# Five expert stages in place of four, and later stages placed by when the tiles end

### What does this kernel compute?

```python
x = x + mamba(layernorm(x))        # selective scan: d_inner 256, 16 states, along the 1024 tokens of a batch
x = x + ffn(layernorm(x))          # 8 experts of 336, the best 2 of each token, softmax weights
x = x + linear_attention(layernorm(x))   # decayed running sums of k*v and k along the tokens, gate, output
# last layer: 8 experts of 512, the best 1 of each token, capacity 256 tokens an expert
tokens = layer_norm(x)
out = tokens_before_norm + weight * expert_out[top1, slot]   # of the layer-normalised input
```

### Which lines change?

The expert layer runs for the parts (0,1), (2,3), (4), (5,6), (7): 23, 23, 15, 23 and 15 tiles, 99 in place of 92 (a single part needs up to 15). The steps are now worked out in lists. A stage's tiles begin 6 steps after its scatter or right after the tiles of the stage before; a part's attention begins one step after its combine, at least 11 steps after the part's before; the last layer's part follows 19 steps after in place of 22, its dispatch one step sooner.

| step of | before | after |
|---|---|---|
| scan, all parts | 15 to 142 | 15 to 142 |
| tiles | 74-96, 106-128, 138-160, 170-192 | 74-96, 106-128, 129-143, 154-176, 177-191 |
| gather of parts 4 to 7 | 166, 172, 198, 204 | 149, 182, 188, 197 |
| attention of parts 0 to 7 | 108, 124, 140, 156, 172, 188, 204, 215 | 108, 119, 140, 151, 162, 188, 199, 210 |
| router of the last layer, part 7 | 237 | 229 |
| number of steps | 257 | 242 |

```diff
-    D_F, D_E, D_C, D_G = 18, 29, 93, 115
-    TILE0 = 14
-    TILE_AT = [TILE0 + p for p in range(NTL)]
-    GATHER_AT = [OUTS_AT[NG - 1] + 4, OUTS_AT[NG - 1] + 10]
+    UNITS = [(0, 1), (2, 3), (4,), (5, 6), (7,)]
+    NTL = [(2 * H * len(unit) + E * (TR - 1)) // TR for unit in UNITS]
+    for unit, ntl in zip(UNITS, NTL):
+        ROUTED.append(scan_at(unit[-1]) + D_F + 11)
+        first_tile = ROUTED[-1] + NT * len(unit) + 6
+        if TILE_STEP:
+            first_tile = max(first_tile, TILE_STEP[-1] + 1)
+        OUTS_STEP += [first_tile + min(m + GRP, ntl) - 1 + 2 for m in range(0, ntl, GRP)]
+        TILE_STEP += [first_tile + m for m in range(ntl)]
+        for m, b in enumerate(unit):
+            GATHER_STEP[b] = OUTS_STEP[-1] + 4 + 6 * m
+            COMBINE_STEP[b] = GATHER_STEP[b] + 5
+    ATT = []
+    for b in range(NB):
+        ATT.append(max([COMBINE_STEP[b] + 1] + [at + 11 for at in ATT[-1:]]))
+    MOE = [at + 19 for at in ATT]
+    STEPS = MOE[-1] + 13
...
-        x2n = sb("x2n", [P, NT, D])
-        x2nT = tokT = sb("x2nT", [P, H])
+        x2nT = sb("x2nT", [P, H])
+        tokT = sb("tokT", [P, H])
...
+        x2n = num.rearrange("p (t d) -> p t d", d=D)
...
-        emap = sb("emap", [P, 2, NTL], U32)
-        sel = sb("sel", [BK, 2, NTL], BF16)
+        emap = sb("emap", [P, NU, MOST], U32)
+        sel = sb("sel", [BK, NU, MOST], BF16)
...
             def dispatch(b, k):
-                if k == 12:
+                if k == 11:
...
-                    if b >= 2:
-                        filled(act, "logits", b - 2)
                     S.activation(x2nT[:, :], filled(act, "attn.T", b), ACT.Copy).then_inc(has_read("attn.T", b), 1)
...
-                    if i and first_part(b):
-                        dve.wait_ge(xs_scattered[(i - 1) % 2], ((i - 1) // 2 + 1) * PARTS * 2 * NT * 16)
+                    if b >= 2:
+                        u0 = UNIT_OF[b - 2]
+                        dve.wait_ge(xs_scattered[u0], len(UNITS[u0]) * 2 * NT * 16)
```

### What did one profiled run look like?

The page is one execution under the profiler, slowest core; times in us unless marked ns, Lnnn a source line. Parts: engine busy times, 40 slices in busy tenths (PEclk is TensorE's granted clock), DMA queues, the critical chain, the costliest instruction groups (busy, mean ns, idle before and its releaser), DMA issues.

```text
span 1210.7 us, 14691 instructions
## 1 busy us (share of the span) xinstructions
PE 863.0 (71%) x4024; PEld 570.7 (47%) x4024; DVE 834.3 (69%) x1871; ACT 648.6 (54%) x1041; POOL 708.1 (58%) x618
## 2 busy tenths in 40 slices
PE   4286785864688998787789977578687878634354
PEld 2032331321346765444556654256586878423254
DVE  3487969976866867878887889996555555566611
ACT  1467364472288888549578863353653454423331
POOL 3587868759865656887747577774127411442123
PEclk9699888885988998899889987688887898756577
DMA  8645435336534666645346556333765455100021
GB/s 275 115 114 129 117 82 130 104 89 166 120 114 113 200 184 191 200 115 157 104 136 182 155 167 181 76 104 99 235 187 152 136 153 158 42 22 12 19 63 31
DMA packets 135378, 155.28 MB, mean 128 GB/s; under 512 B 16069, under 2 KB 85822, under 8 KB 135168
## 3 DMA queue, kind: packets, MB, share of 16 engines
q1 hardware_dynamic: 128208, 138.83, 42.0%
q0 software_dynamic: 7088, 15.51, 4.0%
HBM read 134.35 MB, written 23.25 MB: 130 GB/s over the span
## 4 chain that ended last, share of the span: by engine, by line
PE 34%; DVE 23%; issue 14%; POOL 12%; ACT 9%; SPq 4%; DMA 2%; DVEq 0%; POOLq 0%; ACTq 0%
PE ps L923 8%; PE ps L901 6%; POOL ring L554 5%; PE ps L987 5%; ACT L663 4%; DVE ps L1148 4%; PE ps L941 3%; DVE ring L1148 3%; POOL ring L562 3%; ACT ps L692 2%; PE ps L924 2%; POOL token_scratch L576 2%; PE ps L885 1%; SPq L395 1%; PE ps L1084 1%
## 5 line engine op out<-in xcount | busy, mean ns | idle before, releaser
L554 POOL TENSOR_TENSOR ring<-chan,ring 128x512 f32<-128x512 f32 x256 | 322.3, 1276 | 183.3 <-DVE ps L1148 84.8
L901 PE MATMUL ps<-ring,consts_s 128*128 128x512 f32 x512 | 291.9, 699 | 85.8 <-POOL ring L562 85.5
L663 ACT ACT_TABLE_LOAD x181 | 232.2, 1283 | 68.1 <-PE ps L924 23.3
L923 PE MATMUL ps<-xgT,w_s 128*112 128x128 f32 x1104 | 209.8, 317 | 66.5 <-DVE act_s L1270 48.3
L692 ACT ACTIVATE ps<-chan,neg_a 128x512 f32<-128x512 f32 x256 | 175.8, 690 | 137.5 <-DVE ring L1156 74.4
L923 PEld LDWEIGHTS ps<-xgT,w_s 128*112 128x112 f32 x1104 | 173.3, 197 | 90.9 <-DVE act_s L1270 52.2
L901 PEld LDWEIGHTS ps<-ring,consts_s 128*128 128x128 f32 x512 | 105.7, 223 | 212.1 <-POOL ring L562 113.7
L562 POOL TENSOR_TENSOR ring<-ring 128x512 f32<-128x512 f32 x128 | 164.3, 1284 | 2.8 <-DVE ring L1148 2.5
L1270 DVE TENSOR_TENSOR act_s<-ps,sg 112x384 f32<-112x384 f32 x92 | 50.9, 553 | 122.4 <-PE ps L989 86.4
L924 PE MATMUL ps<-sel,bias_s 72*112 72x128 bf16 x552 | 129.7, 235 | 0.0
L1148 DVE TENSOR_TENSOR_SCAN ring<-ps,carry,ring 128x512 f32<-128x512 f32 x64 | 81.8, 1278 | 47.4 <-ACT ps L692 31.7
(11 more groups left out here) (246 smaller groups left out, 1242.4 us busy)
## 6 DMA issues: line engine op xcount, KB each, us to landing
ring<-bc_scratch SPq DMA_DIRECT2D x128, 512.0 KB, 5.7
w_s<-in_w SPq DMA_DIRECT2D x92, 336.0 KB, 4.0
w_s<-in_w SPq DMA_DIRECT2D x92, 168.0 KB, 5.0
xg<-token_scratch SPq DMA_DIRECT2D x20, 256.0 KB, 5.8
expert_scratch<-yo SPq DMA_DIRECT2D x20, 256.0 KB, 5.7
dispatch_scratch<-ring POOLq DMA_DIRECT2D x1, 2064.0 KB
chan<-dispatch_scratch SPq DMA_DIRECT2D x8, 258.0 KB, 2.9
res<-in_x SPq DMA_DIRECT2D x8, 256.0 KB, 13.0
```

Source lines behind the costliest of these rows:

```text
L554: G.tensor_tensor(bx[:, g % UR, :], dtu[:, b % 2, h, :], bc[:, m % BCR, 0, :], ALU.mult)\
L663: S.preload_act_table_set(which)
L901: mm(yacc[:, h, :], ident, hc[:, (b * N + n) % CR, h, :], start=False, stop=(n == N - 1)).then_inc(acc_done, 1)
L923: mm(o_, w1_s[:, j % W1R, at:at + IC], tokens, start=True, stop=False)
```

### What were the times without the change?

| | kernel before |
|---|---|
| median of the timed runs | 1203.49 us |
| profiled execution: time, span | 1212.52 us, 1210.7 us |
| busy: PE, DVE, ACT, POOL | 863.0, 834.3, 648.6, 708.1 us |
| chain that ended last, by engine | PE 34%, DVE 23%, issue 14%, POOL 12%, ACT 9% |
| mean granted TensorE clock | 0.83 |

### What was expected?

The prediction took three stretches to matter: the scan, the expert tiles left when it ends, and the tail of the last parts. It summed 1203.5 + 14 - 10 - 20 = 1187.5, rounded to 1188 us, range 1166 to 1209.

### Did it help?

The edit cost 1.1% of the run time.

The changed kernel takes 1216.21 us (median of 4 runs, 1213.33 to 1217.28), the kernel before beside it 1203.22 us (1199.61 to 1205.62): a ratio of 1.0107, 95% interval 1.0076 to 1.0138. It is slower: outside the predicted range (1166 to 1209 us), and it moved the other way than forecast.

The account below looks back on a forecast made before the run.

Parts of the forecast that it names:

- step 4: Tail: part 7's second layer and dispatch stand about four steps nearer; no separate size, inside the tail's -20 us.
- Step 1: Scan's end: nine tiles started sooner at 1.5 us each, +14 us; read from rows at 7 and 10 us a step.
- Step 2: After the scan: 38 tiles in place of 40 at 5 us each, -10 us; pause stays about ten steps long.
- Step 3: Tail: part 6 gathered while part 7's tiles run, part 7's gather first after the last tile: about 20 us less.
- The strongest way to slower: Scan and tiles: seven more tiles at 5 us each, nine in steps slowed to 10 us, about 1211 us; slower 0.17.

### Why was the prediction wrong?

**The terms.** The prediction added up +14 us on the scan's end, -10 us for the tiles behind the scan and -20 us for the tail. In the two profiled executions the last scan comes 6.7 us later, the way from it to the last tile product is 6.9 us longer, and the rest 10.2 us shorter: +3.4 us in place of -16.

**The main cause.** The end of this kernel hangs on the attentions of parts 5, 6 and 7, which VectorE runs one behind another among the tiles, and on the last layer's router behind the last of them; it doesn't hang on the last tiles. The new grouping makes this queue begin later. Part 5's attention stands at the same step in both kernels and begins at 1035.0 in place of 1016.4 us: the scan ends 6.7 us later, the pause behind it, in which no stage has tiles, is 23.0 us longer, and the rest of the way is 11.1 us shorter. The steps added at the same time pack the three attentions closer (28.5 and 29.0 us apart, before 45.0 and 31.9), and that only makes up for it: part 7's attention begins at 1092.5 in place of 1093.3 us. So the forecast gain didn't come, and the loss that the traces place lies behind this point: 65.7 us in place of 59.4 to the row numbers by which part 7's tokens are dispatched, the last ones (step 4), and from there to the end 2.1 us less.

That the grouping costs is measured: the new stages with the old steps of attention, router and dispatch took 1224.99 us, 1.0148 of the time before (1.0079 to 1.0216), and there part 5's attention began at 1032.6 us and part 7's at 1106.3 us, 13 us later than before. That the queue sets the end and not the last tiles is borne out by a run with four tiles fewer for part 7, which leaves out the tokens in them. It took 1217.76 us, the changed kernel 1216.21: counted from a step ahead of the difference, part 7 was combined 10 us sooner, and its attention began no sooner. Why part 5's attention comes late is read from the traces alone. Its rows landed at 1032.2 us, but VectorE, which runs its instructions in the order of the steps, had finished the tile product in front of the combine only 0.1 us before; so the tiles and the pause in front of it would have held it as long. The run that put part 5 back beside part 4 didn't isolate it, since it moved all seven more tiles behind the scan, and took 1226.03 us, 1.0147 of the time before.

**Step 1, the scan's end, +14 us for nine tiles that start sooner.** The sum was nearly right for the grouping, the net change was not. From the step where the new tiles start to the last scan the kernel before takes 101.0 us and the new grouping with the old steps 113.2 us, +12.2; with the new steps the four old pairs take 94.4 us (96.4 with part 3's attention put back) and the changed kernel 107.7 us. So the grouping costs the scan 11 to 13 us, and the moved steps of attention and router, to which the prediction gave no term here, took back 5 to 7. What the nine tiles alone cost wasn't separated: five stages with part 5 beside part 4, which have none of the nine in the scan but the ranks and the scatter of the next stage at the same steps as the changed kernel, take 100.8 us, which would leave about 7 us for the tiles. One of the two rows behind the estimate was misread: of the window with four scans in 20 us only the first 8.6 us belong to the scan. The window ahead of it, 800 to 820 us, has four scans too, so 10 us a step could be read there.

**Step 2, two tiles fewer behind the scan, -10 us, and a pause of unchanged length.** This way got 6.9 us longer. The pause was about ten steps long in both lists, but 21.6 us before and 44.6 us after (844.1 to 888.7 us): a pause counted in steps was taken for one of the same length. Before, stage (4,5) had its tiles beside what follows the last scan: part 7's output product, norm and router, part 2's attention, the ranks of the last layer. Now that work fills steps without tiles. The pace of 5 us a tile was too slow for both kernels: from the first product behind the pause to the last it was 4.3 us; in one of the two windows read the products end 14 us before the window does. (By the lists 41 of the old and 39 of the new tiles come behind the scan's last step, not 40 and 38; the difference is the same.) But the pause is not simply lost time. With part 7's norm and router moved behind the first tiles the first product came 3.3 us sooner, and part 5's attention began 1 us later all the same. Scattering (5,6) twice as fast shortened the pause by 7.6 us and lengthened the scan by 5 us from step 129 on.

**Step 3, the tail, -20 us because only part 7 is gathered after the last tile.** This is the step on which the forecast gain rested, and it failed. The rows of part 7 were combined sooner, at 1073.4 in place of 1078.3 us, but its attention began at 1092.5 in place of 1093.3 us, because part 6's had begun at 1063.5 us behind part 5's. I had taken the landing of the last gather for the release of the last attention; in the kernel before it happened to come 15 us ahead of it.

**Step 4, the router and dispatch "about four steps nearer".** They gave time away. With the dispatch one step sooner, part 5's dispatch stands in GpSimd's order between two attention products of part 7 and waits for row numbers that VectorE has ready at 1116.6 us; the second product starts at 1122.5 us though its engine was free at 1113.6 us. From the begin of part 7's attention to its last row numbers it took 65.7 us, before 59.4 us. With the dispatch put back by one step alone the second product started at 1114.3 us, this stretch took 63.0 us and the kernel 1213.76 us, 1.0051 of the time before; the other 3.5 us or so of the stretch stay unexplained. The Trainium skill says in "TensorE: Matmul & The Clock Gate" (its first table) that the queues of ScalarE, VectorE and GpSimdE are strictly first in, first out; these rows agree, a ready product waiting behind four dispatches.

**The steps as a whole.** The prediction counted steps as time saved. With the four old pairs and only the new steps the kernel took 1216.61 us, 1.0083 of the time before, and with part 3's attention and last layer put five steps back 1208.37 us, 1.0019. At its new place that attention's GpSimd products stood among the scatters of the last stage, whose first tile product came at 953.2 in place of 944.6 us. In the new grouping the new steps helped: part 7's attention began at 1092.5 us with them and at 1106.3 us with the old ones, of which the stretch behind it took back a part (1216.21 and 1224.99 us; 1.0107 and 1.0148, with overlapping intervals). So the two halves of the change don't add up: each alone costs as much as both together or more.

**The strongest way to slower** was named as tiles that slow the scan and seven more tiles at full price, 1211 us; its sum holds 10 us where seven tiles at 5 us are named, which would be 35. The time was near it, but that was luck: four tiles fewer changed nothing.

**What stays open.** The traces place 3.4 us of some 13 us, because the profiled execution before was one of its long ones; where its shorter runs save their time no trace here shows. How much of the grouping's cost comes by the longer pause and how much by the order of the attentions behind it wasn't separated. An earlier part 5 alone doesn't bring the end nearer: in the run with the old pairs and part 3's attention put back its attention began 25 us sooner than before, part 7's 1.5 us sooner.

### What carries over to other kernels?

When a list of steps sets the order on in-order engines, a step has no length of its own: before counting saved steps, ask which chain starts last, what releases its first link, and which engine's queue each moved instruction now stands in front of. A rescheduled instruction that waits for another engine (here an attention product or a dispatch on GpSimd) should stand behind work that is already ready, and a few steps can decide it: one step of the dispatch was worth about 2.5 us here (with overlapping intervals), five steps of one attention about 8 us. And when a stage is split, look at the part whose data now come later, not only at the part whose data come sooner.

### What did the runs show of the hardware?

In the scan's last fourteen steps the changed kernel runs fourteen expert tiles in place of five. TensorE in the stretch from 750 to 800 us, in the kernel before and then in the changed one (busy us and count of TensorE, its weight loads, VectorE, ScalarE and GpSimd; granted TensorE clock as a share of full speed, DMA share, GB/s):

```profile
750.00:800.00 50.00, 32.95 (x95) 19.31 (x95) 47.15 (x89) 17.21 (x29) 38.94 (x33) 0.66 0.39 94
```

```profile
750.00:800.00 50.00, 36.84 (x210) 27.94 (x211) 42.80 (x96) 35.11 (x47) 33.47 (x28) 0.87 0.56 161
```

All traces of this study fall on one side or the other. In the four without these tiles the stretch has 95 to 110 matmuls, TensorE is busy for 28.6 to 33.0 us and its mean granted clock is 0.66 to 0.78; in the seven with them it has 210 to 227 matmuls (many of them smaller ones), TensorE is busy for 36.3 to 41.2 us and the clock is 0.83 to 0.92. Both are means between the two levels, 1.2 and 2.4 GHz. So the added matmuls ran in a stretch that was granted more clock with them than without. "TensorE: Matmul & The Clock Gate" (Part 1) of the Trainium skill says that activity releases the throttle; these rows agree. The tiles were not free for that: with the steps of attention and router alike, the new grouping lengthened the scan by 11 to 13 us, of which some 7 us would be the tiles' by the run with part 5 put back beside part 4.
